# Key and query products on two row halves of the array, in a linear-attention and top-k feed-forward kernel

**Trace summary.** How to read it: one execution, slowest core, us unless ns; L and a number is a source line. 1 busy time by engine, 2 the same in 40 slices (tenths; PEclk the granted TensorE clock), 3 DMA queues, 4 the chain that set the end, 5 groups by cost and what they waited for, 6 DMA issues and landing times.

```text
span 215.2 us, 3992 instructions; the slowest of 8 cores (210.2 to 215.2 us)
## 1 busy us (share of the span) xinstructions
PE 168.8 (78%) x1421; PEld 124.1 (58%) x1421; DVE 123.2 (57%) x392; ACT 92.4 (43%) x258; POOL 68.9 (32%) x94
## 2 busy tenths in 40 slices
PE   0138599998999999999999999999545974484471
PEld 0023377885877777888778778888333133333320
DVE  1565865599999999995515140600475028617623
ACT  2121644386796867868762655555200024010000
POOL 0431734368788888794412221000000000000000
PEclk9999856699999999999999999999955896555557
DMA  4995910000000000000000002999999800000002
GB/s 105 247 286 157 300 70 2 3 2 0 3 0 5 0 5 0 2 3 0 3 0 0 0 3 69 318 282 357 329 289 332 285 25 0 5 0 0 3 0 97
DMA packets 11379, 19.28 MB, mean 90 GB/s; under 512 B 1840, under 2 KB 8416, under 8 KB 10976
## 3 DMA queue, kind: packets, MB, share of 16 engines
q1 hardware_dynamic: 11216, 19.04, 28.0%
q10 hardware_dynamic: 144, 0.00, 0.0%
HBM read 18.51 MB, written 0.52 MB: 88 GB/s over the span
## 4 chain that ended last, share of the span: by engine, by line
PE 63%; DVE 17%; issue 7%; SPq 4%; DMA 4%; POOL 1%; ACT 1%; DVEq 0%; POOLq 0%
PE ps_f L762 25%; PE ps_o L762 13%; PE ps_s L762 10%; PE ps_qk L762 5%; DVE reached L1394 4%; DMA wg_raw<-wg 4%; PE ps_v L762 4%; PE ps_t L826 3%; PE ps_qk L826 2%; DVE flags L1418 2%; DVE silu_qk L1331 1%; DVE xh L1109 1%; SPq L459 1%; PE ps_t L762 1%; SPq L457 1%
## 5 line engine op out<-in xcount | busy, mean ns | idle before, releaser
L627 ACT ACTIVATE ps_f<-ps_f 128x512 f32<-128x512 f32 x32 | 18.7, 584 | 23.3 <-PE ps_f L762 23.3
L762 PE MATMUL ps_f<-reached,ones_b 128*128 128x15 bf16 x320 | 12.7, 176 | 17.8 <-DVE reached L1394 17.7
L762 PE MATMUL ps_f<-h_hi,pat_hi 128*128 128x512 f32 x64 | 25.7, 402 | 0.0
L762 PE MATMUL ps_f<-h_hi,pat_lo 128*128 128x512 f32 x64 | 25.0, 391 | 0.0
L762 PE MATMUL ps_f<-h_lo,pat_hi 128*128 128x512 f32 x64 | 25.0, 390 | 0.0
L513 POOL TENSOR_TENSOR rstd<-var_eps,nhalf 128x1 f32<-128x1 f32 x24 | 14.0, 601 | 29.9 <-DVE var_eps L1104 29.9
L762 PEld LDWEIGHTS ps_f<-reached,ones_b 128*128 128x128 bf16 x320 | 10.6, 104 | 20.7 <-DVE reached L1394 20.7
L762 PE MATMUL ps_s<-q_bd,keo 128*128 128x256 f32 x64 | 17.7, 425 | 0.0
L1109 DVE TENSOR_SCALAR xh<-x_all,moments,rstd 128x256 f32<-128x256 f32 x16 | 13.2, 825 | 3.7 <-POOL rstd L513 3.7
L762 PEld LDWEIGHTS ps_s<-q_bd,keo 128*128 128x128 f32 x64 | 12.6, 207 | 2.7 <-issue 0.2
L762 PEld LDWEIGHTS ps_f<-h_hi,pat_lo 128*128 128x128 f32 x64 | 12.0, 188 | 2.6
(11 more groups left out here) (198 smaller groups left out, 386.6 us busy)
## 6 DMA issues: line engine op xcount, KB each, us to landing
wp_sb<-wp_t SPq DMA_DIRECT2D x2, 4096.0 KB, 23.5
pat_raw<-pat_t SPq DMA_DIRECT2D x1, 2048.0 KB, 9.9
outpat_sb<-outpat SPq DMA_DIRECT2D x1, 2048.0 KB, 17.4
wmod_sb<-wmod SPq DMA_DIRECT2D x1, 1024.0 KB, 11.7
wout_sb<-wout_t SPq DMA_DIRECT2D x1, 1024.0 KB, 15.8
x_all<-x SPq DMA_DIRECT2D x1, 896.0 KB, 9.6
wmod_sb<-wmod SPq DMA_DIRECT2D x1, 512.0 KB, 6.4
pv_sb<-pv SPq DMA_DIRECT2D x1, 512.0 KB, 12.3
```

Of the source, the lines that this page charges most:

```text
L627: act.activation(ps_f[n % 2][:, :], ps_f[n % 2][:, :], ACT.Gelu, accum_out=acc[:, b, j, half:half + 1]).then_inc(gelu_done, 1)
L762: return pe.matmul(out_ap, lhsT, rhs, start=start, stop=stop, skip_group_check=True)
```

**Timings so far.**

| | before |
|---|---|
| time, median of 3 runs | 217.03 us (215.81 to 217.44) |
| span of the profiled execution | 215.2 us (cores: 210.2 to 215.2) |
| TensorE busy | 168.8 us, 78% |
| VectorE busy | 123.2 us, 57% |
| ScalarE busy | 92.4 us, 43% |
| GpSimd busy | 68.9 us, 32% |
| masked query copies, ScalarE L704, 32x256 | 32 of 372 ns, 11.9 us |
| masks, VectorE L1146, 128x512 | 16 of 683 ns, 10.5 us |

**Computes.**

```python
h = layernorm(x) * (1 + ca) + sa                    # x: (4, 1024, 256)
q, k = rope(silu(h @ Wq)), rope(silu(h @ Wk))       # 16 heads of 16
v = h @ Wv
energy = einsum('bhnd,bhmd->bhnm', q, k) * tril     # no softmax
out = einsum('bhnm,bhmd->bhnd', energy, v)
out = layernorm(out * sigmoid(h @ Wg1 @ Wg2)) * ln_w + ln_b
x = x + ga * (out @ Wo)
h = layernorm(x) * (1 + cb) + sb
# then: gelu(h @ patterns.T) averaged over the sequence, three top-k
# selections with small products between them, one row added to x
```

**Patch.** Even heads and odd heads of a query were spread over four slots, one for each 32 lanes, by four copies of 32 lanes into a tile that was cleared once. Now there are two slots: two copies of all 128 lanes are multiplied by a 0/1 column (`slots`), so that nothing has to be cleared. The matmul for four slots over 128 rows becomes two matmuls, each of 64 rows and two slots, on the two row halves of the array; the first half's results go to bank `ps_s[0]`, the second's to `ps_s[1]`. The banks so hold another order of heads, and `attention_out` reads `blocks` in that order. Both banks are complete only at the end of all products. A constant of 128 x 2 is loaded in addition, between `evenodd` and `cos_sb`.

```diff
-        q_bd = place("q_bd", [P, KT, 2, 4, CH])
+        q_bd = place("q_bd", [P, KT, 2, 2, CH])
...
+            sp.dma_start(slots[:], slots_c).then_inc(const_in, 16)
...
-            pool.memset(q_bd[:], 0.0).then_inc(vbd_zero, 1)
...
-            act.wait_ge(vbd_zero, 2)
+            act.wait_ge(vbd_zero, 1)
...
-                    wait(act, pair_ps[KT - 1], t)
+                    wait(act, pair_ps[0], t)
+                    wait(act, pair_ps[1], t)
...
-                    for r in range(4):
-                        lanes = slice(32 * r, 32 * (r + 1))
-                        act.activation(q_bd[lanes, :, :, r, :], q_ps[lanes].rearrange("p k (s n) -> p k s n", s=2), ACT.Copy)
+                    for slot in range(2):
+                        act.activation(q_bd[:, :, :, slot, :], q_ps.rearrange("p k (s n) -> p k s n", s=2), ACT.Copy,
+                                       scale=slots[:, slot:slot + 1])
...
-                        last = mm(ps_o[rows, at:at + 2 * HD], blocks[:, t % 2, half, s * 4 + r, :],
+                        last = mm(ps_o[rows, at:at + 2 * HD], blocks[:, t % 2, r // 2, (half * 2 + s) * 2 + r % 2, :],
...
             def head_products(t):
+                for g in range(2):
+                    wait(pe, blocks_ready[g], t)
                 for k in range(KT):
-
-                    wait(pe, blocks_ready[k], t)
                     for s in range(2):
-                        last = mm(ps_s[k][:, s * 4 * CH:(s + 1) * 4 * CH], keo[:, k, s, :, :], q_bd[:, k, s, :, :])
-                    last.then_inc(pair_ps[k], 1)
+                        cols = slice((k * 2 + s) * 2 * CH, (k * 2 + s + 1) * 2 * CH)
+                        for g in range(2):
+                            rows = slice(g * CH, (g + 1) * CH)
+                            last = mm(ps_s[g][:, cols], keo[rows, k, s, :, :], q_bd[rows, k, s, :, :])
+                            if k == KT - 1 and s == 1:
+                                last.then_inc(pair_ps[g], 1)
...
-CONSTS = 4
+CONSTS = 5
...
+        "slots_c": np.stack([p // 32 % 2 == 0, p // 32 % 2 == 1], 1).astype(np.float32),
```

More of the change, by code:

```diff
@@ L71, in adaln_program @@
 def adaln_program(nc, x, wq, wk, wv, wo, wg1, wg2, ln, pat_t, wp_t, pv, wout_t, outpat, c_t, wmod,
-                  identity, tril_c, diag_c, evenodd_c, cos_c, sin_c, spread_c,
+                  identity, tril_c, diag_c, evenodd_c, slots_c, cos_c, sin_c, spread_c,
                   fold_c, selrows_c, upper_c, levels_c, units_c, half_c, out):
@@ L168, in adaln_program @@
         evenodd = place("evenodd", [P, 2])
+        slots = place("slots", [P, 2])
         ln_sb = place("ln_sb", [P, 2, KT])
```

**Effect.** Faster: a run takes 0.72% less time than it did.

| | before | after |
|---|---|---|
| time, median of 20 runs | 216.70 us (215.47 to 218.59) | 215.51 us (213.60 to 218.30) |
| ratio to before, 95% interval | | 0.9928 (0.9899 to 0.9957) |
| span of the profiled execution, slowest core | 215.2 us | 212.2 us |
| spans of its cores | 210.2 to 215.2 us | 207.6 to 212.2 us |
| TensorE busy on the slowest core | 168.8 us | 159.5 us |

A forecast was written before the change was run, and what follows sets the result against it. The prediction took VectorE to bound the middle tiles and TensorE's chain the first, second and last two. Gains of 0.9 + 0.4 + 0.9 + 0.9 = 3.1 us, less 0.8 us, gave 214.7 us, range 212.5 to 217.3.

The forecast's parts named there:

- Row halves overlap: TensorE's products of keys and queries: two row halves run side by side, 1.99 us becomes about 1.1 a tile at full clock.
- the strongest way to the other side: Row halves run in sequence: sixteen instructions cost 0.3 us more, first mask about 1 us later, 218.5 us; no separate chance.
- No gain in the middle: Middle tiles: VectorE is busy 9.95 of 10 us, so shorter products only lengthen TensorE's wait for it.
- the last two: Products of the last two tiles, in the chain where TensorE goes on without waiting for VectorE: 0.9 us less each.
- four pieces in the chain: Of eight tiles' products, four stand in the chain without a following VectorE wait: first, second and last two.
- The first two tiles: First tile's products shed 1.7 us at half clock, worth about 0.9; second leaves about 0.4 because masks wait for nearly all products.
- ScalarE, GpSimd and the transfer: ScalarE saves 0.6 us a tile with slack; GpSimd's dropped 0.95 us clearing precedes a wait; extra start transfer costs 0.45 issue.
- some of the gain will meet VectorE: Part of the gain is lost at VectorE; with the small transfer at the start, 0.8 us is taken off.

**Why the prediction was nearly right, and which term of it failed.**

I had forecast 214.7 us from 217.03, 2.3 us less; measured were 215.51 us, 0.9928 of before, 1.2 us less by the medians and 1.5 us by the ratio. The time lies in the stated range (212.5 to 217.3). The change is within 1%, to which I had given a chance of 0.39, less than the 0.50 for more than 1% faster. That the number came so near is in part luck, as the sum at the end shows.

Below, the ruler is VectorE's `silu_qk`, which comes once for each of the 8 tiles about every 10 us, read on cores whose TensorE clock stayed at 2.4 GHz through attention.

**The main cause.** The change makes a tile's head products 0.90 us cheaper on TensorE (from the start of the state products ahead of them to the second matmul behind them: 3.72 us before, 2.82 after), eight times 0.90 = 7.2 us, of which about 1.3 us shortens the kernel: about 1.0 us behind the last `silu_qk` (33.12 to 32.10 us on cores at full clock) and 0.35 us behind the first tile (10.35 to 10.00). All steps between keep their length. When the products were done twice, middle steps stayed at 9.89 us, those two stretches grew by 0.88 and 0.28 us, and the kernel took 216.53 us, 0.9998 of before (0.9963 to 1.0032): that one doubling spends about the whole gain.

**Row halves overlap: right.** I had read this from column halves (four instructions of 128 columns within 0.27 us) and sized it at 0.9 us a tile; 0.90 was measured. In the trace after, instructions of the two halves start in pairs, within 2 ns, a pair every 0.11 us. With all eight of one half ahead of the eight of the other, the distance of 2.82 us becomes 3.38, and even then three pairs at the turn start together, worth about 0.33 of the remaining 0.34 us. That leaves next to nothing to other reasons. It also answers the strongest way to the other side that I had named, halves that run one after the other, at 0.3 us more than before and 218.5 us in all: sixteen instructions at 0.11 us would be about 1.8 us, as long as the eight before at 0.22, and not longer. The Trainium skill's page "TensorEngine Tiling (Array Packing)", under Key Properties, says that tiles operate independently; the pairs, and 1.27 us against 1.61 for the same sixteen instructions, agree.

**No gain in the middle: right.** I had argued from VectorE being busy 9.95 of 10 us, so that a shorter product only lengthens TensorE's wait. TensorE's wait for the silu did grow, from 0.2 to 1.2 us a step. The busy share alone says less than it seems, though: with 0.5 us of VectorE's work (`pat_lo`) taken out, the steps shortened by 0.2 us only, before and after the change alike (9.68 and 9.69 us). In the full kernels the step goes from the silu through TensorE up to the output product and then through VectorE's work to the next silu. Only 0.2 us below lie two more limits: the way through TensorE's state products, which binds in the lightened kernel after, and TensorE's whole work of a step, which binds in the lightened kernel before. The head products stand behind the state products and are part of the last limit alone.

**The step that failed: "the last two", 0.9 us each.** The products of the last two tiles both stood in the chain before as pieces of 1.92 us, and I counted both in full. The last one did give 0.90. The one before it gave 0.1. TensorE's first instruction behind it, before and after, each on a core at full clock:

```profile
90.27 0.38 PE L826 MATMUL ps_qk<-ident,z 128*128 128x128 f32 x2
88.78 0.41 PE L828 MATMUL ps_qk<-ident,z 128*128 128x128 f32 x2 [0.77 <-DVE silu_qk L1339]
```

Before, the silu starts at 89.35 us and TensorE goes on at 90.27, 0.92 us later; after, with TensorE waiting, the distance is 88.78 - 87.96 = 0.82. The chain names the one who came last, and VectorE had come 0.1 us ahead of it. I had also counted four pieces in the chain where there are five: the third tile's, of 1.93 us, I left out without a reason, and it gave nothing (silu 3 to 4 took 10.87 us before and 10.90 after, silu 4 to 5 9.89 in both).

**The first two tiles were mis-sized as well.** I had 0.9 us for the first and 0.4 for the second. The first gave 0.35 us on the pair of cores compared, up to 0.70 against the other undisturbed ones (10.35 to 10.70 before, 10.00 after). With one half's products all ahead of the other's it took 10.00 too, so something else holds this step there. The second tile gave nothing (10.87 and 10.90). My 0.9 came from a profiled core whose clock had been granted at half just there, with products of 3.71 us; four of the eight cores had such a stretch and four had not. For such cores the 0.9 us is not refuted: with 6.8 us at half clock around these products, silu 2 to 3 took 13.0 us in two cores before, and 11.9 us in the one comparable core of a kernel with the changed products (the one in which GpSimd had another operation first). That is one core of one execution.

**ScalarE, GpSimd and the transfer: right.** With the row halves kept, but the queries copied by four copies into a cleared tile and no extra constant loaded, the kernel took 215.53 us, 0.9951 (0.9910 to 0.9992), and differs on the ruler from the changed kernel by 0.1 us at the end. The two new copies took 480 ns each and not the 420 that I had put.

**Corrected sum.** 0.35 to 0.7 (first tile) + 0.1 + 0.9 = 1.35 to 1.7 us, less 0.5 us in three of eight cores, where the step ahead of the last silu became longer (shown at the end), against 1.5 us measured by the ratio. The terms that I had added, 0.9 + 0.4 + 0.9 + 0.9 = 3.1 us, were too large by 1.4 to 1.75 us together. The 0.8 us that I had taken off, for a small transfer and for "some of the gain will meet VectorE", covered about half of that without saying where.

**What to carry to other kernels.**

Before counting an operation that stands in the chain, look how much later it ended than the next one that its follower waits for; that distance, not its duration, is the most that a faster one can give: here 0.1 us for a piece of 1.92. In a pipeline in steps, find the loop from one step to the next, and ask whether the operation lies on it or beside it; doubling the operation shows that at once. Lightening the busiest engine shows how close the next limit is, here 0.2 us. Where cores run the same program with different phases and clocks, compare stretches between the same two events on undisturbed cores, since spans of the slowest core mix three or four causes.

**What the runs showed of the hardware that was not expected.**

**A race of nanoseconds between GpSimd and VectorE.** After, in three of eight cores, the step before the last silu takes 9.95 us and not 9.46; before, in none. Timeline of such a core (start, us):

```profile
88.57 0.92 POOL L564 TENSOR_TENSOR pat_lo<-pat_raw,pat_hi 128x342 fp32r<-128x342 f32 x1
88.58 1.06 DVE L1235 CAST h_hi<-h3T 128x256 fp32r<-128x256 f32 x1
```

And of a core without it:

```profile
84.86 1.07 POOL L564 TENSOR_TENSOR pat_lo<-pat_raw,pat_hi 128x342 fp32r<-128x342 f32 x1
84.87 0.28 DVE L1235 CAST h_hi<-h3T 128x256 fp32r<-128x256 f32 x1
```

Started 0.01 us behind GpSimd's operation, the cast takes 1.06 or 0.28 us. In the first case it ends 0.15 us after GpSimd's operation, which takes 0.92 us; in the second GpSimd's takes 1.07. It looks as if one of the two waits for the other. When GpSimd had another operation first, the cast took 0.28 to 0.32 us in all eight cores.

The lines round to 10 ns, but the start times in the traces are in nanoseconds, and they tell the two cases apart. Before, the cast starts between 1 ns ahead of GpSimd's operation and 4 ns behind it, and always takes 0.28 us. After, it starts 7 to 14 ns behind. Over the 56 cores of all kernels in which the two start together, it took 0.28 us in every core with a distance of up to 9 ns and 1.04 to 1.06 us in every core with 11 ns or more; at 10 ns it went either way. The long cast came in none of the 16 cores of the kernels with the old products, and in 19 of the 40 with the new ones. Why the distance grew by some nanoseconds with the change stays open. So it is a lasting cost of the changed kernel, about 0.5 us in such a core, and not the chance of one execution.

The Trainium skill's "GPSIMD Engine Reference", Key points, says that GpSimd shares its SBUF interfaces with VectorE, with contention when VectorE's instruction runs in a 2-port mode or reads two SBUF inputs. The two durations of the cast agree with a shared path; which mode the cast ran in, no run shows.

**Clearing on GpSimd stretches VectorE's work.** Start of the kernel before, one core: `xh`, with about 0.9 us at most elsewhere, takes as long as the two clearings together, and ends 0.14 us after the second.

```profile
8.64 1.80 POOL L518 MEMSET v_bd<- 128x2048 f32 x1
8.73 2.75 DVE L1109 TENSOR_SCALAR xh<-x_all,moments,rstd 128x256 f32<-128x256 f32 x1 [0.47 <-POOL rstd L513]
...
10.39 0.95 POOL L519 MEMSET q_bd<- 128x1024 f32 x1
```

After, on another core, with one of the two gone:

```profile
8.41 1.80 POOL L520 MEMSET v_bd<- 128x2048 f32 x1
8.50 1.86 DVE L1117 TENSOR_SCALAR xh<-x_all,moments,rstd 128x256 f32<-128x256 f32 x1 [0.47 <-POOL rstd L515]
...
19.00 3.58 PE L764 MATMUL ps_f<-wmod_sb,silu_c 128*1 128x512 f32 x8 [2.39 <-DMA wmod_sb<-wmod]
```

In the kernel that keeps the row halves but copies into a cleared tile again, that clearing is half as large (0.52 us), and `xh` takes 2.32 us, between the two. After the change VectorE is through 0.9 us sooner, but TensorE then waits for the rest of `wmod`, 2.39 us in this core and 1.2 on average over the eight, against 0.7 on average before. The first silu starts at 20.2 us on average before and at 20.1 after.

**The clock differs between cores.** In the profiled execution before, four of the eight cores had a long stretch at 1.2 GHz (6.8 to 10.3 us) between about 24 and 36 us, and silu 2 to 3 took 13.0 to 14.2 us there; after, none had, and one core had a stretch of 3.4 us there. Of the variants, one core had a long one with all products of one half ahead of the other's, two with the products twice, one with GpSimd's piece moved, one in the light kernel before, and none with four copies or in the light kernel after. Each is a single execution, so whether the change makes that stretch rarer is open.
